# Router and dispatch in segments of 8, 8 and 16 tiles, with the dense work listed in another order

### What is the reference?

```python
xn = layernorm(x)                                     # x: (16, 256, 128)
# attention-like part, 16 heads of 8
s = sum((q * k), -1) / sqrt(128)                      # q, k, v = xn by 8x8 matrices
attn = softmax(s, axis=0)[..., None] * v.sum(axis=1)[:, None]
# experts
scores = softmax(xn @ gate_w + gate_b)
top_vals, top_idx = top_k(scores, 2)
y = sum over the two: weight * ((silu(xn @ w1[e] + b1[e]) * (xn @ w3[e] + b3[e])) @ w2[e] + b2[e])
# shared expert, inner width 352
z = (silu(xn @ sw1 + sb1) * (xn @ sw3 + sb3)) @ sw2 + sb2
return x + attn + y + z
```

### What does the change do?

The choice, the ranking and the dispatch are done in three segments of 8, 8 and 16 tiles. The functions `first`, `second` and `third` on VectorE are split into single operations, which other work stands between. GpSimd no longer does any norms, and no longer waits for the PACE tables. ScalarE does the norms of groups 1, 3, 5, 6 and 7, VectorE those of 0, 2 and 4. All four engines' lists of dense work are in a new order. `down(6)` and `down(7)` stand before steps 3 and 5 of the loop, `add_z(6)` and `add_z(7)` before steps 4 and 6, and the steps up to the sixth use one PSUM bank for the transposes of the gate. Four of the nine last stores are issued by SyncE's queue.

```diff
-POOLED = (4, 5)
+BY_ACT = (1, 3, 5, 6, 7)
+BY_DVE = (0, 2, 4)
+SEG = ((0, 8), (8, 16), (16, 32))
+SEG_BANK = (4, 7, 4)
+SEG_GROUPS = (2, 4, 8)
-TAIL_OUT = (2, 0, 3, 1, 4, 5, 6, 7, 8)
+TAIL_OUT = (2, 3, 0, 1, 6)
+TAIL_SP = (4, 5, 7, 8)
+SOLO = 6
-G_BANK = (4, 7)
-PACE_UP = {0: 4, 1: 5, 4: 6, 14: 8, ...}
-PACE_Y = {12: 1, 17: 2, 22: 3, ...}
-PACE_W = {21: 1, 24: 2, 26: 3, ...}
-PACE_Z = {10: 1, 16: 2, 39: 4, ...}
...
+        def ra_bank(j):
+            return 5 if j < SOLO else 5 - j % 2
...
 GpSimd
-            for g in POOLED:
-                pool.wait_ge(s_rs, g // 2 + 1)
-                for t in range(g * GT, (g + 1) * GT):
-                    ins = pool.tensor_scalar(XR[:, t, 0:P], X[:, t, :], mv[:, t, 0:1], rstd[:, t:t + 1], ...)
...
+            def dispatch(k, i):
+                h = min(i, 2)
+                tiles = slice(i * QT, (i + 1) * QT)
+                pool.wait_ge(s_ix[k], h + 1)
+                pool.wait_ge(s_cw, 2 * h + 1 + k)
+                if k == 1:
+                    pool.wait_ge(d_sc[0][i], 16 * QT)
+                    ch.sync(pool.tensor_copy(XR[:, tiles, TOK:CWT + 1], alt[:, tiles, :]))
+                for t in range(tiles.start, tiles.stop):
+                    pool.indirect_dma_start(xslot, bass.IndirectOffsetOnAxis(ap=idx[:, k, t:t + 1], axis=0),
+                                            XR[:, t, :], None).then_inc(d_sc[k][i], 16)
+            for i in (0, 2):
+                dispatch(0, i)
+                dispatch(0, i + 1)
+                dispatch(1, i)
+                dispatch(1, i + 1)
...
 ScalarE
+            def norm(g):
+                act.wait_ge(s_nm, ...)
+                for t in range(g * GT, (g + 1) * GT):
+                    ins = act.activation(XR[:, t, 0:P], X[:, t, :], ACT.Identity, bias=nmr[:, t:t + 1], scale=rstd[:, t:t + 1])
+                ins.then_inc(s_xp, 1)
...
 VectorE, its list (the dense part cut)
-            first(0)
-            second(0)
-            third(0)
-            rank(0)
-            weigh(0)
-            index(0, 0)
...
+            peak(0)
+            shift(0)
+            tied(0)
+            invert(2)
+            top_rank(0)
...
+            rank(0)
+            stats(6)
+            index(0, 0)
+            stats(7)
+            index(1, 0)
+            peak(1)
...
+            index(1, 1)
+            weigh(1)
+            index(0, 1)
+            peak(2)
...
+            both(2)
+            rank(2)
             gated(0, 0)
-            first(1)
+            index(1, 2)
+            score(0)
+            gated(1, 1)
             add_z(0)
...
 TensorE, its list from the logits of the last groups on
             logits(6)
             logits(7)
-            ...
-            down(0)
-            pe.wait_ge(k_mbd, 2)
-            up(2, 0)
-            project(0)
-            pe.wait_ge(s_vs, 1)
-            up(2, 1)
-            down(1)
-            pe.wait_ge(s_dl, 2)
-            project(1)
-            up(2, 2)
-            rank(1)
+            mixers()
+            early(4)
+            early(5)
+            up(2, 0)
+            up(2, 1)
+            rank(2)
+            project(0)
+            down(0)
+            project(1)
+            project(2)
+            down(1)
+            up(2, 2)
+            fold(0)
             up(3, 0)
...
-            steps(run, {0: lambda: down(6), 1: lambda: down(7)})
+            steps(run, {3: lambda: down(6), 5: lambda: down(7)})
...
 SyncE
+            for i in TAIL_SP:
+                c, w = TAIL[i]
+                sp.wait_ge(s_f2, TAIL_DVE.index(i) + 1)
+                sp.dma_start(out_v[:, c:c + w, :], X[:, c * CL:(c + w) * CL, :].rearrange(...)).then_inc(d_o, 16)
```

More of the change, by code:

```diff
@@ L224, in build @@
         cd, ca, cp = sem("cd"), sem("ca"), sem("cp")
+        s_nm = sem("s_nm")
+        s_ix = [sem(f"s_ix{k}") for k in range(2)]
         k_fz, k_bf, k_wbd, k_mbd, k_bh, k_bl, k_keep, k_warm = (sem(n) for n in ("k_fz", "k_bf", "k_wbd", "k_mbd", "k_bh", "k_bl", "k_keep", "k_warm"))
@@ L234, in build @@
         k_s1, k_r1 = (sem(n) for n in ("k_s1", "k_r1"))
-        d_sc = [[[sem(f"d_sc{k}{h}{q}") for q in range(2)] for h in range(2)] for k in range(2)]
+        d_sc = [[sem(f"d_sc{k}{i}") for i in range(NT // QT)] for k in range(2)]
         d_rx = [sem(f"d_rx{u}") for u in range(UN)]
@@ L313, in scattered @@
                 for k in range(2):
-                    for q in range(2):
-                        sp.wait_ge(d_sc[k][h][q], 16 * QT)
+                    for i in (2 * h, 2 * h + 1):
+                        sp.wait_ge(d_sc[k][i], 16 * QT)
             held = [sp.alloc_register(f"slot{v}") for v in range(HELD)]
@@ L447, in invert @@
                 dve.reciprocal(v, v).then_inc(s_rs, 1)
+                if any(g // 2 == q for g in BY_ACT):
+                    dve.wait_ge(s_rs, q + 1)
+                    dve.scalar_tensor_tensor(out=nmr[:, q * QT:(q + 1) * QT], in0=mv[:, q * QT:(q + 1) * QT, 0], scalar=-1.0,
+                                             in1=v, op0=ALU.mult, op1=ALU.mult).then_inc(s_nm, 1)
             def norm(g):
@@ L454, in norm @@
                 ins.then_inc(s_xn, 1)
-            def half(h):
-                return slice(h * HT, (h + 1) * HT)
             def flat(v, h):
[L460 to L468, removed]
+                return v[:, part(h)].rearrange("p t e -> p (t e)")
@@ L469, in first, with logit, peak, shift @@
+            def logit(h):
+                n = SEG[h][1] - SEG[h][0]
+                return PS[:, SEG_BANK[h], 0:n * NE].rearrange("p (t e) -> p t e", e=NE)
+            def peak(h):
+                dve.wait_ge(s_gl, SEG_GROUPS[h])
+                ch.sync(dve.tensor_reduce(sm[:, MX, part(h)], logit(h), AX.X, ALU.max))
+            def shift(h):
+                dve.tensor_tensor(lg[:, part(h)], logit(h), over_e(sm[:, MX, part(h)], h), ALU.subtract).then_inc(s_dl, 1)
                 dve.wait_ge(s_dl, h + 1)
-                ch.sync(dve.scalar_tensor_tensor(out=eq[:, v], in0=lg[:, v], scalar=0.0, in1=rev_b,
+            def tied(h):
+                ch.sync(dve.scalar_tensor_tensor(out=eq[:, part(h)], in0=lg[:, part(h)], scalar=0.0, in1=rev(h),
@@ L474, in first, with strike, peak2 @@
+            def strike(h):
                 ch.sync(dve.scalar_tensor_tensor(out=flat(lg2, h), in0=flat(m1, h), scalar=-BIG, in1=flat(lg, h),
                                                  op0=ALU.mult, op1=ALU.add))
-            def second(h):
-                v = half(h)
-                dve.tensor_reduce(sm[:, MX2, v], lg2[:, v], AX.X, ALU.max).then_inc(s_m2, 1)
+            def peak2(h):
+                dve.tensor_reduce(sm[:, MX2, part(h)], lg2[:, part(h)], AX.X, ALU.max).then_inc(s_m2, 1)
@@ L481, in second, with tied2 @@
                 dve.wait_ge(s_m2, h + 1)
[L482 to L491, removed]
+            def tied2(h):
+                ch.sync(dve.tensor_tensor(eq[:, part(h)], lg2[:, part(h)], over_e(sm[:, MX2, part(h)], h), ALU.is_equal))
@@ new lines, in ranks2, with low_rank, low_mask, both @@
+            def ranks2(h):
+                ch.sync(dve.tensor_tensor(eq[:, part(h)], eq[:, part(h)], rev(h), ALU.mult))
+            def low_rank(h):
+                ch.sync(dve.tensor_reduce(sm[:, R2, part(h)], eq[:, part(h)], AX.X, ALU.max))
+            def low_mask(h):
+                ch.sync(dve.tensor_tensor(m2[:, part(h)], over_e(sm[:, R2, part(h)], h), rev(h), ALU.is_equal))
+            def both(h):
+                ch.sync(dve.tensor_tensor(by_expert(mbf, h), m1[:, part(h)].rearrange("p t e -> p e t"),
+                                          m2[:, part(h)].rearrange("p t e -> p e t"), ALU.add))
@@ L493, in weigh @@
             def weigh(h):
-                v = half(h)
+                v = part(h)
                 dve.wait_ge(s_exg, 2 * h + 2)
@@ L505, in rank @@
                 dve.wait_ge(k_keep, 1)
-                dve.tensor_tensor_scan(cum[:, h].rearrange("p e t -> p (e t)"), keep.rearrange("p e t -> p (e t)"),
-                                       mbf[:, h].rearrange("p e t -> p (e t)"), 0.0, ALU.mult, ALU.add).then_inc(s_cum, 1)
+                at = slice(SEG[h][0] * NE, SEG[h][1] * NE)
+                dve.tensor_tensor_scan(cum[:, at], (keep16 if h == 2 else keep8).rearrange("p e t -> p (e t)"), mbf[:, at],
+                                       0.0, ALU.mult, ALU.add).then_inc(s_cum, 1)
+            placed = [0, 0]
             def index(k, h):
-                v = half(h)
-                m, r = ((m1, R1), (m2, R2))[k]
+                n = SEG[h][1] - SEG[h][0]
+                m = (m1, m2)[k]
                 dve.wait_ge(s_rk, h + 1)
[L514 to L518, removed]
+                for o in range(2):
+                    if placed[o]:
+                        dve.wait_ge(s_ix[o], placed[o])
+                ch.sync(dve.tensor_tensor(eq[:, part(h)], PS[:, SEG_BANK[h], 0:n * NE].rearrange("p (e t) -> p t e", e=NE),
+                                          m[:, part(h)], ALU.mult))
```

(286 more changed lines are left out.)

174 lines of the change are left out of this document (68 added, 106 removed).

### Where does the old version spend its time?

One profiled execution on the slowest core, in us unless ns is written; L12 is line 12 of the kernel. 1 busy time (PEld: TensorE's weight loads), 2 busy tenths in 40 slices (PEclk: granted clock), 3 DMA queues, 4 the chain that ended last, 5 costly groups with the idle time before them and its releaser, 6 DMA issues.

```text
span 274.9 us, 4869 instructions
## 1 busy us (share of the span) xinstructions
PE 227.7 (83%) x1317; PEld 174.1 (63%) x1317; DVE 172.1 (63%) x493; ACT 115.2 (42%) x338; POOL 151.9 (55%) x171
## 2 busy tenths in 40 slices
PE   8989993999979959787888768878888778897890
PEld 6655681954755646256777667767877667797640
DVE  5998836768767677595555355455654555464685
ACT  2378854023022522322544344444545445464510
POOL 7236575567566767560455545546655555555550
PEclk9999989599999998999999999999999999899998
DMA  6999311112347521010122332232323476345358
GB/s 203 346 404 295 97 60 38 45 59 79 101 120 227 148 86 62 34 64 2 50 71 75 82 85 81 73 91 73 88 81 98 128 191 213 85 147 160 114 164 265
DMA packets 27580, 33.59 MB, mean 122 GB/s; under 512 B 4819, under 2 KB 23507, under 8 KB 27203
## 3 DMA queue, kind: packets, MB, share of 16 engines
q1 hardware_dynamic: 20788, 21.30, 27.2%
q0 software_dynamic: 4576, 9.91, 10.8%
q10 hardware_dynamic: 2192, 2.10, 2.2%
HBM read 18.95 MB, written 14.33 MB: 121 GB/s over the span
## 4 chain that ended last, share of the span: by engine, by line
PE 65%; DVE 20%; another core or an unknown queue 6%; issue 5%; ACT 2%; DMA 1%; DVEq 0%
PE PS L1136 16%; PE PS L1115 16%; PE PS L988 6%; PE PS L956 4%; PE PS L1124 4%; PE PS L955 4%; PE PS L1125 3%; PE PS L1105 3%; DVE XR L452 3%; PE PS L943 2%; PE PS L924 2%; DVE fw L737 2%; PE PS L965 2%; DVE rxl L729 2%
## 5 line engine op out<-in xcount | busy, mean ns | idle before, releaser
L425 POOL DMA_INDIRECT ydram<-fw x79 | 75.6, 957 | 68.0 <-DVE fw L737 43.9
L416 POOL DMA_INDIRECT xslot<-XR,idx x64 | 62.1, 970 | 34.9 <-issue 16.1
L1136 PE MATMUL PS<-fw 89*128 (+1 forms) x316 | 50.5, 282 | 1.7 <-ACT fw L885 1.0
L1115 PE MATMUL PS<-w13h,rxh 128*128 x79 | 33.0, 417 | 20.5 <-DVE rxl L729 17.4
L737 DVE TENSOR_SCALAR fw<-PS,fw 128x128 f32<-128x128 f32 x79 | 27.6, 349 | 34.5 <-PE PS L1136 32.2
L1136 PEld LDWEIGHTS PS<-fw 89*128 89x128 f32 (+1 forms) x316 | 41.9, 192 | 4.7 <-issue 4.0
L733 DVE TENSOR_TENSOR prod<-prod,PS 128x176 f32<-128x176 f32 x79 | 26.7, 337 | 23.5 <-ACT prod L881 17.0
L877 ACT ACTIVATE rxh<-PS 128x128 fp32r<-128x128 f32 x79 | 22.0, 278 | 45.2 <-PE PS L1105 40.5
L988 PE MATMUL PS<-sw,sS 128*128 128x128 f32 (+1 forms) x192 | 28.3, 314 | 8.9 <-DVE sS L582 4.6
L988 PEld LDWEIGHTS PS<-sw,sS 128*128 128x128 f32 (+1 forms) x192 | 27.1, 226 | 12.5 <-issue 6.9
L881 ACT ACTIVATE prod<-PS 128x176 f32<-128x176 f32 x79 | 25.0, 316 | 23.5 <-issue 12.0
(11 more groups left out here) (146 smaller groups left out, 338.1 us busy)
## 6 DMA issues: line engine op xcount, KB each, us to landing
fw<-xslot SPq DMA_DIRECT2D x79, 72.0 KB
fw<-in_w SPq DMA_DIRECT2D x1, 2816.0 KB, 16.0
X<-in_x SPq DMA_DIRECT2D x8, 256.0 KB, 5.8
XR<-ydram SPq DMA_DIRECT2D x4, 512.0 KB, 4.2
out<-X ACTq DMA_DIRECT2D x7, 256.0 KB
fw<-in_w SPq DMA_DIRECT2D x1, 1536.0 KB
xnT<-ydram SPq DMA_DIRECT2D x3, 512.0 KB
ydram<-fw POOLq DMA_INDIRECT x79
```

What stands on the lines that cost most here:

```text
L416: pool.indirect_dma_start(xslot, bass.IndirectOffsetOnAxis(ap=idx[:, k, t:t + 1], axis=0), XR[:, t, :], None).then_inc(d_sc[k][h][q], 16)
L425: pool.indirect_dma_start(ydram, bass.IndirectOffsetOnAxis(ap=RX[:, v, TOK:TOK + 1].bitcast(I32), axis=0), yb[:, v, :], None).then_inc(d_y ...
L1115: ins = pe.matmul(PS[:, 2 + b, 0:F2], x[:, b, :], w[:, bass.ds(e * F2, F2)], start=(k == 0), stop=(k == 2))
L1136: ins = pe.matmul(PS[:, 6 + b, 0:P], raT[0:n, b, k * P:(k + 1) * P], w2[0:n, bass.ds(e * 2 * P + k * P, P)], start=(k == 0), stop=(k == 1))
```

### How long did it take before?

| | before |
|---|---|
| median of 3 runs | 279.06 us |
| profiled execution, its own time | 276.74 us |
| span of the profile | 274.9 us |
| mean granted TensorE clock | 0.964 |
| PE busy | 227.7 us (83%) |
| DVE busy | 172.1 us (63%) |
| ACT busy | 115.2 us (42%) |
| POOL busy | 151.9 us (55%) |

### What was predicted before the run?

Up to the first loop step, near 120 us, TensorE's dense work and its holes were taken to bind; about half of some 14 us, 7 us, would return: 279 - 7 = 272 us, range 264 to 279 us.

### Did it help?

Slower: a run takes 14.9% more time than it did.

The changed kernel takes 325.1 us (median of 10 runs, 319.36 to 330.17) against 279.59 us for the kernel before (277.29 to 283.5, 10 runs). The ratio is 1.149, with a 95% interval of 1.141 to 1.157: slower by 15%. Ratios with an interval compare the fast runs alone, where the medians are of all runs and have a quotient of 1.163. The profiled execution took 323.54 us, with a span of 321.7 us.

What follows compares the result with a forecast made beforehand.

Steps and rivals of the forecast that it cites:

- The dispatch doesn't bind: GpSimd's 64 transfers, without listed waits, need about 81 us and end near 110 us, before the loop needs them.
- The hole of 6.69 us on VectorE: Before the loop, VectorE stood still 6.69 us for an unknown queue; TensorE then waited 4.58 us for the gated product.
- the unknown queue's stop: VectorE's wait for an unknown queue, 6.69 us, expected to stay somewhere in its list, so only half the gain comes.
- Half of the 14 us of holes and slow clock back: Before the loop, TensorE's 8.6 us idle and 5.5 us of slower clock make some 14 us; 7 us come back.
- The way to a slower kernel: Three rounds of choice before gating and ScalarE's 20 tiles of norms leave TensorE without dense work near 40 us: 284 us.
- two holes of 4.58 us: In the slower case, two more TensorE waits of the 4.58 us kind, less nothing regained, would give 284 us.
- The loop itself: The expert loop's own step isn't touched by the change.
- the last two down-products: Moved into the loop, they cost TensorE 2.84 us each there, as ahead of it.
- the few tenths forecast for the second store queue: The second store queue may give a few tenths of a us.

### Why was the prediction wrong?

The prediction was 272 us, faster by 7 us, with a range of 264 to 279 us. The kernel got slower by 15%, to 325.1 us.

- **The main cause.** The change removed the listed waits (the PACE tables) before GpSimd's 64 dispatches. With these waits alone removed from the kernel before, the time was 1.149 times as long (318.78 beside 277.01 us), and the whole change has 1.149 as well. The dispatches then run as two trains of 32 transfers, some 41 us each, and in these trains TensorE's semaphore updates reach the other engines up to 31.57 us after the end of the product. VectorE stood still 13.41 and 15.42 us and ScalarE 31.01 us in one wait, TensorE ran out of work behind them, and its granted clock in three stretches fell to 0.54, 0.61 and 0.50, between the 1.2 GHz and the 2.4 GHz level or at the lower. The loop began 45.2 us later.
- **"The dispatch doesn't bind."** This step failed. It counted the dispatch as a stream with an end of its own: 0.96 us and 0.3 us of issue for each transfer, 81 us together, ending near 110 us. The length was right, as the two trains took 41.7 and 40.8 us, 82.5 us, but the second could only start at 79.3 us, when VectorE had its indices, and ended at 120.1 us. Above all the step left out what the stream does to the others while it runs, and so put the removal of the waits at nothing; it cost the 15%. The changed kernel with no listed waits but five small GpSimd operations after each 8 transfers took 282.89 us, 1.027 times the kernel before, though its last dispatch ended later, at 131.5 us.
- **The hole of 6.69 us on VectorE was read as a given.** The prediction took the unknown queue's stop to be a cost of the place that stays in the list. It was the symptom itself: the 24 products that VectorE waited for ended at 38.74 us, GpSimd's train of ten ended at 41.9 us, and VectorE started at 43.73 us. A wait that ends on "remote", on an engine that waits only for TensorE, is a question to put to the times of the product and of GpSimd beside it.
- **Half of the 14 us of holes and slow clock back.** This gain, put at 7 us, did not come. Without listed waits and with five small GpSimd operations after each 8 transfers, the changed lists were at 1.027 (1.016 to 1.037) and the old ones at 1.020 (1.011 to 1.029) of the kernel before. With three such operations the changed kernel was at 0.995 (0.986 to 1.003). With five, its loop began 3.3 us earlier than in the kernel before, and its steps gave 4.2 us back, which a dispatch that lasted to 131.5 us may explain; that part is argued from one trace.
- **The way to a slower kernel.** The prediction's strongest one, choice and norms that starve TensorE, at 284 us, was the wrong mechanism. With the old order of choice and norms, and only the listed waits gone, the loss was the same. Its sum was off as well: two holes of 4.58 us on 279 us make 288 us.
- **What held.** The loop itself didn't change (137.9 and 138.2 us), with the last two down-products inside it. The end after the last addition fell from 3.2 to 2.7 us (274.9 - 271.67 and 321.7 - 319.02 us), which fits the few tenths forecast for the second store queue, though no run changed the stores alone.

### What carries over to other kernels?

A wait that orders nothing can still be what lets another engine's reports through. Before pacing is removed from a run of indirect transfers on GpSimd, look for waits in the trace that end on an unknown queue shortly after a train's end, and compare the profiled end of TensorE's product with the start of its consumer; where they lie microseconds apart during trains of ten, trains of 32 will be worse. If the lists around it are redone, the pacing must be redone with them: old tables on new lists still cost 5.8%, and a gap of three small operations after each 8 transfers, blind to what the other engines do, got within the uncertainty of the kernel before.

### What did the runs show of the hardware?

- During unbroken indirect transfers from GpSimd (0.96 us each, 0.30 us apart), TensorE's semaphore updates came up to 31.57 us late with the changed lists and 33.08 us with the old ones, while complete records of VectorE's, ScalarE's and GpSimd's updates in this stage were late by 0.01 us. The 16 DMA engines were on the mean busy for only 0.18 to 0.25 of the time in these stretches, so it was not their throughput together; a single one of them is not ruled out.
- The hold outlasts the train: by 1.8 us after one of ten (41.9 to 43.73 us) and by 4.3 us after one of 32 (120.1 to 124.36 us). Some updates get through within a long train, but late: at 54.1, 63.2 and 107.5 us in the changed kernel, by 14.8, 22.2 and 18.2 us. This looks like a backlog that grows with the train, but what holds it was not found. The Trainium skill, in Perfetto Trace Analysis, "DMA Instruction — SWDGE (GPSIMD)", says that the profiled end of such a transfer is when its descriptors are written, not when its data has moved. The traces agree: where GpSimd waited for the landing of its transfers, it stood still another 1.4 to 1.6 us after the row's end in most gaps. That this work is what held the updates isn't shown.
- The longer the gaps, the smaller the lateness. The latest update on record came 31.57 us late with none, 10.9 us with gaps of 1.6 to 1.9 us after each 8 transfers, 5.1 us with gaps of 2.2 us and 4.0 us with gaps of 3.6 us. GpSimd was busy in the longer ones, and they helped all the same.
- TensorE itself is slowed in a long train. In the kernel before without its listed waits, a down-product of 24 matmuls, all of them on record, has 19 in 3.64 us and the last five at 104.25, 106.35, 108.45, 110.55 and 113.35 us, with nothing shown that TensorE waits for, where all 24 take 2.84 us at full clock. So it is not the reports alone that are late.
- Every execution on record has its span and clock from the profiler. No run shows whether the hold is the same where no trace is taken.
